# Two cross-attention and feed-forward layers on one core: a written-out order with one query stream, and layer 1's reciprocal row sums spread through DRAM

**Profile.** One profiled execution on the slowest core, in us unless ns is written; L12 is line 12 of the kernel. 1 busy time (PEld: TensorE's weight loads), 2 busy tenths in 40 slices (PEclk: granted clock), 3 DMA queues, 4 the chain that ended last, 5 costly groups with the idle time before them and its releaser, 6 DMA issues.

```text
span 3782.0 us, 50720 instructions
## 1 busy us (share of the span) xinstructions
PE 3584.5 (95%) x16896; PEld 2804.7 (74%) x16896; DVE 1948.3 (52%) x2504; ACT 1767.7 (47%) x2487; POOL 1179.2 (31%) x591
## 2 busy tenths in 40 slices
PE   8999999899999999999889999998999999999998
PEld 7666678787787787787676656786877877877876
DVE  5666212455455455455556663124554554554555
ACT  3678522454354454454236785224543544544542
POOL 5688743111111111111256887431111111111112
PEclk9999999999999999999999999999999999999999
DMA  5111334202002002000251113342021020021002
GB/s 176 42 43 29 101 115 137 78 29 68 29 29 67 29 29 67 29 29 28 74 176 44 41 29 101 115 137 78 29 68 29 29 67 29 29 67 29 29 28 73
DMA packets 187100, 231.86 MB, mean 61 GB/s; under 512 B 19728, under 2 KB 128272, under 8 KB 186832
## 3 DMA queue, kind: packets, MB, share of 16 engines
q1 hardware_dynamic: 186832, 228.36, 19.2%
HBM read 181.64 MB, written 33.82 MB: 57 GB/s over the span
## 4 chain that ended last, share of the span: by engine, by line
issue 71%; POOL 27%; PE 1%; POOLq 0%; DVE 0%; ACT 0%; DVEq 0%
POOL pl L1308 10%; POOL gl L1308 9%; POOL qwl L1308 4%; POOL cl L1308 2%; POOL act L1369 0%; PE ps L672 0%; PE ps L673 0%; PE ps L674 0%; POOL x L1395 0%; POOL rstd L1322 0%; POOL vw L1340 0%; POOL kp L1349 0%; POOLq L1311 0%; PE ps L738 0%; POOL vx L1341 0%
## 5 line engine op out<-in xcount | busy, mean ns | idle before, releaser
L1066 ACT ACTIVATE ph<-ps 128x512 fp32r<-128x512 f32 x768 | 457.1, 598 | 811.3 <-PE ps L813 811.3
L1308 POOL TENSOR_TENSOR gl<-graw,gh 128x1024 fp32r<-128x1024 f32 (+1 forms) x204 | 420.7, 2063 | 1177.5 <-ACT gh L1066 1177.5
L1444 DVE TENSOR_TENSOR pl<-ps,ph 128x512 fp32r<-128x512 f32 x768 | 520.9, 685 | 391.3 <-ACT ph L1066 391.3
L1658 DVE TENSOR_REDUCE nmax<-ps 128x1 f32<-128x1536 f32 x256 | 449.8, 1757 | 388.6 <-PE ps L674 388.6
L1308 POOL TENSOR_TENSOR qwl<-qraw,qwh 128x1024 fp32r<-128x1024 f32 x64 | 152.4, 2381 | 1271.6 <-ACT qwh L1066 1271.6
L1066 ACT ACTIVATE gh<-graw 128x1024 fp32r<-128x1024 f32 (+1 forms) x204 | 188.5, 924 | 674.3 <-PE ps L674 632.6
L1308 POOL TENSOR_TENSOR pl<-e,ph 128x1024 fp32r<-128x1024 f32 x192 | 454.2, 2382 | 94.2 <-ACT ph L1150 93.2
L813 PE MATMUL ps<-ident,e 128*128 128x128 f32 x3072 | 457.4, 272 | 5.9 <-ACT e L1237 5.7
L813 PEld LDWEIGHTS ps<-ident,e 128*128 128x128 f32 x3072 | 380.0, 141 | 107.5 <-ACT e L1237 11.2
L1237 ACT ACTIVATE e<-ps,nmax 128x1536 f32<-128x1536 f32 x256 | 394.2, 1540 | 89.6 <-DVE nmax L1658 89.6
L1519 DVE TENSOR_REDUCE half<-ps 128x1 f32<-128x512 f32 x512 | 344.7, 687 | 116.1 <-PE ps L761 113.5
(11 more groups left out here) (179 smaller groups left out, 6477.0 us busy)
## 6 DMA issues: line engine op xcount, KB each, us to landing
graw<-in_wo_dram SPq DMA_DIRECT2D x80, 512.0 KB, 3.3
qraw<-in_wq_dram SPq DMA_DIRECT2D x64, 512.0 KB, 4.1
craw<-in_ctxT_dram SPq DMA_DIRECT2D x32, 512.0 KB, 3.7
graw<-in_w_kv_dram SPq DMA_DIRECT2D x48, 256.0 KB, 2.7
graw<-in_wq_dram SPq DMA_DIRECT2D x16, 512.0 KB, 4.5
qp<-qh SPq DMA_DIRECT2D x128, 64.0 KB, 2.0
graw<-in_wbase_dram SPq DMA_DIRECT2D x16, 512.0 KB, 3.4
graw<-in_w_kv_dram SPq DMA_DIRECT2D x16, 512.0 KB, 3.8
```

Source lines behind the costliest of these rows:

```text
L1066: return sc.activation(o, i, ACT.Copy, scale=scale)
L1308: return po.tensor_tensor(o, i, h.bitcast(F32), ALU.subtract)
L1444: return v.tensor_tensor(o, i, h.bitcast(F32), ALU.subtract)
L1658: v.tensor_reduce(nmax[:, j % 2, t:t + 1], ps[:, s_bank(j, t):s_bank(j, t) + 3, :].rearrange("p a n -> p (a n)"), X, ALU.max, negate=True) ...
```

**Old kernel.**

| what | before |
|---|---|
| median of 3 runs | 3783.33 us |
| profiled execution, its own time | 3783.91 us |
| its span in the profile | 3782.0 us |
| DVE busy, ACT busy, POOL busy | 1948.3, 1767.7, 1179.2 us |
| 256 matrix transposes of the reciprocals (PE) and 64 copies after them (ACT) | in each batch 128 and 32 |
| stretch 900 to 1880 us (layer 1 attention, batch 0, most of it): PE busy | 937.12 of 980 us |
| stretch 1880 to 1990 us (end of batch 0's last product, start of batch 1): PE busy | 93.12 of 110 us |
| stretch 2800 to 3782 us (layer 1 attention and last stage, batch 1): PE busy, mean granted clock | 935.06 of 982 us, 0.99 |

**Reference program.**

```python
x = x + L0_xattn(layernorm(x), ctx)   # 32 heads of 32, 8 key/value heads, 1024 keys from ctx, rmsnorm weight
x = x + L0_ffn(layernorm(x))          # base 1024x1024 plus 8 rank-16 experts, top 2
x = x + L1_xattn(layernorm(x), ctx)   # 32 heads of 128, 4 key/value heads, 1536 keys
x = x + L1_ffn(layernorm(x))          # 64 rank-8 experts, top 16

# L1_xattn
hs = concat([context, latents], axis=1)
q = latents @ Wq                      # [512, 4 groups x 8 heads x 128]
k = hs @ Wk; v = hs @ Wv              # [1536, 4 x 128]
attn = softmax(q @ k.T / sqrt(128))   # 512 x 1536 for each of 32 heads
out = (attn @ v) @ Wo
```

**Modification.** All loops over batches and groups are written out. Layer 1's query heads form one stream over all 32 heads of a batch: heads 0 and 1 of the next group are projected within heads 6 and 7 of the group before, and head 2 among the first score tiles of its group. The reciprocals go from `rinv` to a DRAM tensor `inv1s` and come back broadcast over 128 partitions into `rb1`; the transposes, the copy and their semaphores are gone, and the scaling reads `rb1` at a stride of four elements. The first query tiles of a batch are loaded and split earlier; keys and values have separate semaphores; keys' last 512 columns of group 0 are staged in place instead of through DRAM. The next batch's first two weight and context tiles are loaded before the batch's output is stored. In layer 0, the sums, folds, inverses and the split of the maxima stand at other places in the streams, and the high half of that split is made by VectorE instead of ScalarE.

```diff
@@ -428,16 +436,17 @@
                 def wq1_tile(n):
                     return wq1.rearrange("(c p) n -> p c n", p=P)[:, :, ds(n * P, P)]
-                def load_ctx(pas, c):
+                def load_ctx(pas, c, of=b):
                     if c >= 2:
-                        wait(ctx_lo, b * (2 * DC) + (pas * DC + c - 1))
-                    sp.dma_start(craw[:, c % 2, :], ctxT[ds(b, 1), c * P:(c + 1) * P, :].rearrange("a p s -> p (a s)")).then_inc(ctx_landed[c % 2], 16)
+                        wait(ctx_lo, of * (2 * DC) + (pas * DC + c - 1))
+                    sp.dma_start(craw[:, c % 2, :], ctxT[ds(of, 1), c * P:(c + 1) * P, :].rearrange("a p s -> p (a s)")).then_inc(ctx_landed[c % 2], 16)
                 for c in range(DC):
-                    load_g(G_KV0 + c, rows(w_kv0, c, 0, 512), 512)
-                    load_ctx(0, c)
+                    if b == 0 or c >= 2:
+                        load_g(G_KV0 + c, rows(w_kv0, c, 0, 512), 512)
+                        load_ctx(0, c)
                     if c == 1:
...
@@ -555,13 +564,14 @@
                         store_sum(g - 1, 3)
                         load_sums(g - 1)
                     next_q(g, 1)
+                    store_sum(g, 0)
                     if g > 0:
                         store_inverses(g - 1)
-                        load_inverses(g - 1)
-                    store_sum(g, 0)
                     if more:
                         pack_max(g + 1)
-                    else:
+                    if g > 0:
+                        load_inverses(g - 1)
+                    if not more:
                         load_g(G_WO0 + 2, rows(wo0, 2))
                         load_g(G_WO0 + 3, rows(wo0, 3))
...
+                load_q(head1(b, 0, 0), wq1_tile(0))
                 load_g(G_KV1, rows(w_kv1, 0))
                 load_g(G_KV1 + 1, rows(w_kv1, 1))
                 for i in range(8):
                     store(ST_V1 + i, A_V1 + i, v1_dst(0, i), v1_dst(1, i))
                 load_g(G_KV1 + 2, rows(w_kv1, 2))
                 load_g(G_KV1 + 3, rows(w_kv1, 3))
-                load_q(head1(b, 0, 0), wq1_tile(0))
                 wait_stores(ST_V1, ST_KV1)
                 load_k1(0, 0, S)
                 load_v1(0, 0, C0)
                 for c in range(4, DC):
                     load_g(G_KV1 + c, rows(w_kv1, c))
-                for i in range(8):
+                load_q(head1(b, 0, 1), wq1_tile(1))
+                for i in range(1, 8):
                     if i < 4:
                         store(ST_KV1 + i, A_KV1 + i, k1_dst(0, i, S), k1_dst(1, i, S))
                     else:
                         store(ST_KV1 + i, A_KV1 + i, v1_dst(0, C0 + i - 4), v1_dst(1, C0 + i - 4))
-                wait(*stored(b, ST_KV1))
-                load_k1(0, S, S1)
-                wait_stores(ST_KV1, NST)
...
-                def head_weights(h, more):
-                    for j in range(1, R1):
+                def load_head(h, j):
+                    if h * R1 + j < H1:
                         load_q(head1(b, h, j), wq1_tile(h * R1 + j))
-                    for c in range(DC):
-                        if c == 4 and more:
-                            load_q(head1(b, h + 1, 0), wq1_tile((h + 1) * R1))
+                def load_wo1(h, c):
+                    load_g(G_WO1 + c, wo1[ds(h * (R1 * HD1) + c * P, P), :], extra=h * DC)
+                def store_inv1(u, j):
+                    wait(rinv_done, u + 1)
+                    sp.dma_start(inv1s[ds(u, 1), :].rearrange("a (p t) -> p (a t)", p=P), rinv[:, j % 2, :]).then_inc(inv1_stored, 16)
+                def load_inv1(u):
+                    wait(act_done, u + 1)
+                    wait(inv1_stored, u * 16 + 16)
+                    sp.dma_start(rb1[:, :], inv1s[ds(u, 1), :].to_broadcast([P, T])).then_inc(rb1_landed, 16)
+                for h in range(KV1):
+                    load_wo1(h, 0)
+                    load_wo1(h, 1)
+                    if h == 0:
+                        load_head(h, 2)
+                    for j in range(R1):
+                        load_head(h, j + 3)
+                        store_inv1(unit1(b, h, j), j)
+                        load_inv1(unit1(b, h, j))
+                        if j == R1 - 2 and h + 1 < KV1:
                             wait(s_ready, tile1(b, h + 1, 0, 0))
                             load_k1(h + 1, 0, S)
                             load_k1(h + 1, S, S1)
-                            wait(p_used, chunk1(b, h + 1, 0, 0) + NUSED)
-                            load_v1(h + 1, 0, C0)
-                            load_v1(h + 1, C0, C1)
-                        load_g(G_WO1 + c, wo1[ds(h * (R1 * HD1) + c * P, P), :], extra=h * DC)
-                with sp.Fori(0, KV1 - 1) as h:
-                    head_weights(h, True)
-                head_weights(KV1 - 1, False)
+                    for c in range(2, 4):
+                        load_wo1(h, c)
+                    if h + 1 < KV1:
+                        wait(p_used, chunk1(b, h + 1, 0, 0) + NUSED)
+                        load_v1(h + 1, 0, C0)
+                        load_v1(h + 1, C0, C1)
+                    for c in range(4, DC):
+                        load_wo1(h, c)
                 for c in range(DC):
                     load_g(G_Z + c, rows(aw, c, 0, N1), N1)
                 for c in range(ZB):
                     load_g(G_BW + c, rows(bw, c))
+                if b + 1 < B:
+                    wait(p_used, chunk1(b, KV1 - 1, R1 - 1, C1 - 1) + (1 + NUSED))
+                    for c in range(2):
+                        load_g(G_KV0 + c, rows(w_kv0, c, 0, 512), 512, 0, b + 1)
+                        load_ctx(0, c, b + 1)
                 for t in range(TT):
                     wait(acc_evac, b * NACC + (A_BW + 2 * t + 3))
                     sp.dma_start(out[ds(b, 1), t * P:(t + 1) * P].rearrange("a p d -> p (a d)"), x[:, t, :]).then_inc(out_stored, 16)
...
@@ -796,9 +833,8 @@
                         pe.wait_ge(q_lo, head1(b, h, j) + 2)
-                        pe.wait_ge(qt_lo, head1(b, h, j) + 1)
-                        if j >= 3:
-                            pe.wait_ge(rb_done, unit1(b, h, j) - 1)
+                        if h > 0 or j > 1:
+                            pe.wait_ge(qt_lo, head1(b, h, j) + 1)
                     for c in cs:
                         mm = mm3(ps[:, q_bank(j), :], qwh[:, c, :], qwl[:, c, :], xh[:, c, :], xl[:, c, :], c == 0, c == DC - 1)
...
-                    pe.wait_ge(ready, count)
-                    for t in range(TT):
-                        tr = pe.transpose(ps[:, bank, t * P:(t + 1) * P], src(t), ident[:, :])
-                    tr.then_inc(rb_ready, 1)
                 def scores0(g, j, u):
...
-                with pe.Fori(0, KV1) as h:
+                for h in range(KV1):
+                    def emptied1(k):
+                        pe.wait_ge(acc_evac, b * NACC + (h - 1) * 8 + (A_WO1 + k + 2))
                     def scores1(j, t):
                         a = tile1(b, h, j, t)
+                        if j == 0 and t < 2:
+                            emptied1(3 * t + 2)
+                        if j == 0 and t == 0:
+                            pe.wait_ge(k1_landed, b * (14 * 16) + (2 + 4 * h) * 16)
...
                     def pv1(j, c):
                         if c == 0:
+                            if j == 0:
+                                pe.wait_ge(v1_landed, (b * KV1 + h + 1) * 64)
+                                emptied1(PVB)
                             pe.wait_ge(act_done, unit1(b, h, j) + 1)
                         pe.wait_ge(p_lo, chunk1(b, h, j, c) + (1 + NPT))
                         mm3(ps[:, PVB, :], v1h[:, c, :], v1l[:, c, :], ph1[:, c % PT1, :], pl1[:, c % PT1, :],
                             c == 0, c == C1 - 1).then_inc(p_used, 1)
-                    pe.wait_ge(acc_evac, b * NACC + h * 8 + (A_WO1 - 3))
-                    q_project(h, 0, list(range(DC)))
-                    pe.wait_ge(kv_landed, b * (KV1 * KVL) + h * KVL + KVL)
-                    pe.wait_ge(acc_evac, b * NACC + h * 8 + (A_WO1 + 1))
-                    scores1(0, 0)
-                    scores1(0, 1)
-                    q_project(h, 1, [0, 1])
-                    scores1(0, 2)
-                    q_project(h, 1, [2, 3])
-                    scores1(0, 3)
-                    q_project(h, 1, [4, 5, 6, 7])
+                    if h == 0:
+                        emptied1(TB1[0])
+                        q_project(h, 0, list(range(DC)))
+                        scores1(0, 0)
+                        emptied1(QB)
+                        q_project(h, 1, [0, 1])
+                        scores1(0, 1)
+                        q_project(h, 1, [2, 3])
+                        scores1(0, 2)
+                        q_project(h, 1, [4, 5, 6, 7])
+                        scores1(0, 3)
+                    else:
+                        scores1(0, 0)
+                        scores1(0, 1)
+                        emptied1(QB)
```

(162 more changed lines are left out.)

**After the run.** Faster: a run takes 0.84% less time than it did.

The changed kernel takes 3750.8 us (median of 4 runs, 3748.25 to 3752.0) beside 3782.61 us before in the same measurement: ratio 0.9916, 95% interval 0.9899 to 0.9933. That is 31.8 us faster, against 59 us predicted and outside the predicted range. The profiled execution took 3752.0 us, with a span of 3750.2 us.

A forecast was written before the change was run, and what follows sets the result against it. The prediction took TensorE as the bound, busy 3584.5 of 3782 us. Its terms, 38 + 10 + 8 + 7 + 5 - 9 = 59 us saved, gave 3724 us, 8 times in 10 between 3700 and 3746.

The forecast's parts named there:

- The 38 us for the transposes: Layer 1 heads: removing 256 reciprocal transposes from TensorE, 38.4 us of busy time, saves all 38 us.
- The DRAM way is hidden: Each layer 1 head: reciprocals' store and broadcast load take some 4 to 6 us, hidden within more than 20 us.
- 10 us at the second batch's start: Second batch's first context chunk no longer queues behind the first batch's end: 10 of 13.9 us taken back.
- 8.2 us for the first query weights: First query weights split before the key and value banks are emptied: 8.2 us saved for both batches.
- 5 us for the evacuated query: TensorE's waits for the evacuated query, 10.7 us, halve: 5 us saved.
- 7.1 us for the values: Values awaited only before the value products: 7.1 us saved.
- Nothing for the halves of the probabilities: TensorE's waits for the probability halves `pl`: the prediction's sum held no term for them.
- 9 us lost at the starts of groups: Six later groups: one projection covers first row maxima and exponentials, four score tiles end right before needed; 1.5 us lost each.
- Layer 0 as nothing: Layer 0's shifted sums and folds were counted as no gain and no loss.
- The strongest way to be slower: Reciprocals late behind weight loads in one queue: 2 us in each of 64 heads, 128 us, giving 3852; slower 0.03.

**Why the prediction was wrong.**

**The 38 us for the transposes: wrong, and the main miss.** The prediction took the 256 transposes' 38.4 us of busy time as time saved, because TensorE is busy 95% of the span and never stood in front of them. It did stand right behind them. At a head's end the next score tile waits for the last exponential of the next head, 1.76 us of row maximum on VectorE and 1.54 of exponential on ScalarE after the tile before it. Between the two score tiles TensorE has only three chunks of transposes and value products. The reciprocals' transposes filled part of that gap. Without them the wait grew from 0.31 to 0.67 us, as much as their spacing of 0.36, and the head takes 28.4 us in place of 28.5. (That spacing also makes 38 too much by itself: the 64 groups of four hold 64 x 0.36 = 23 us of the stream.) With the DRAM way alone in the old order the kernel took 3786.1 us, 1.0015 of before; with the transposes put back into the changed kernel it took 3744.6 (ratio 0.9905 against the changed kernel's 0.9916). The main cause of the measured 31.8 us is therefore the new order and not the removal of the transposes: with them still in TensorE's stream the change took 36 us off (3780.8 to 3744.6), and their removal gave nothing in either order. In the profiles of the kernel before and of this variant, half of the gain is standing time (197.5 to 177.5 us, 8 of them between the batches), and half is a shorter busy time of the same 16896 matmuls at the same mean clock of 0.986 (3584.5 to 3564.3), whose cause no run separates.

**The gap is a chain, and its slack was in ScalarE's order.** With the query weights' split and one copy moved out of the exponential's way, and nothing else, the changed kernel took 3707.8 us, and its wait for exponentials fell from 67.2 to 34.3 us. This shows that the head boundary was paced by that chain and not by TensorE's own work. Putting the transposes into that kernel cost 7.4 us. They are worth something only once the wait behind them is short.

**The DRAM way is hidden: right.** Store and load land in a median of 1.4 and 3.7 us and no engine stands for them. The change has a small cost that I had not priced: the scaling, reading its factors at a stride of four, takes 1081 ns in place of 680, and in the old order TensorE's waits for it rose from 3.8 to 10.6 us; in the new order they are 2.2.

**10 us at the second batch's start: right.** From the end of batch 0's layer 1 attention to the first score of batch 1's layer 0, 196.8 us became 188.1, so 8.7 us. **8.2 us for the first query weights: right**, 0.7 is left. **5 us for the evacuated query: about right**, its waits fell by 7.7. **7.1 us for the values: wrong.** Their row is gone, but the same place now stands 3.51 us for the exponential.

**Nothing for the halves of the probabilities: wrong, in the other direction.** TensorE's waits for these halves (`pl`) fell from 30.4 to 9.0 us. At the ends of groups there were eight of some 1.72 us. With projections of the next group's heads in heads 6 and 7 six of them are gone, and the last group of each batch, which has no such projections, still stands 1.3: some 11 us, which I had left out of the sum. The other eight, of 2.08 us at the starts of groups, are no such gain: the wait for the exponential took their place.

**9 us lost at the starts of groups: mechanism right, size wrong.** All eight starts stand 3.52 us with nothing behind the fourth score tile, because the next score tile asks for all four exponentials. Swapping that tile with half a projection in the six later ones took the changed kernel to 3715.6 us, about 31 us less, of which 16.8 are this wait. The mis-sized term is the 1.5 us per group; the wait measures 3.52, and what the swap took off it 2.8 in wait and about 5 in time (31 / 6). Beside the kernel before, though, the six starts lost nothing: there they stood 1.50 us for the evacuated query and 2.08 for the halves, 3.58 together.

**Two costs that no term held.** GpSimd now splits query weights for the next group ahead of the output weights, and TensorE stands 1.88 us before six output products; with the order reversed the kernel took 3727.9 us, about 21 less. And the clock: at a mean of 0.981, with only the levels 1.0 and 0.5 (2.4 and 1.2 GHz) granted, 3.8% of 3750 us, or 142 us, ran at 1.2 GHz in the profiled execution, against 2.8% of 3782, or 106 us, before. Those 36 more cost at most half of that, 18 us, and by the 0.983 and 0.984 of the other executions only about half as much. All five variants made from the changed kernel, each with less standing than it, had 0.985 to 0.990 in their profiles. The busy time of the same 16640 matmuls tells part of the split: 3551.3 us in the changed kernel, 22.5 less with the swap at the starts of groups and 13.4 less with GpSimd's order reversed, beside 14.0 and 10.0 less of standing. Slower matmuls at the lower clock fit this, but no run changed the clock by itself, so the split between wait and clock stays an estimate.

**Layer 0 as nothing: right in the sum.** The stretch of its attention took 352.7 us before and 351.1 after in batch 0, and 353.2 and 353.3 in batch 1. What its longer single waits (0.90 to 1.84 us) and a clock of 0.96 in place of 0.98 cost was made up within it.

The strongest way to be slower, reciprocals arriving late, did not happen.

**What to carry to other kernels.**

Work taken off the busiest engine is saved only where the next thing in its stream is ready. Look at the wait right behind the removed instructions, and if one is there, trace its chain; here the saving lay in ScalarE's order, not in TensorE's work. When in-order streams are rearranged, check in every engine what now stands ahead of an urgent instruction; one split of weights too early on GpSimd cost about 21 us. Busy shares don't show any of this: TensorE read 95% before, after, and in the kernel with the earlier exponential, 73 us faster than before.

**What the runs showed of the hardware.**

Short standing of TensorE costs more than itself. The output product of group 2 in batch 0 is the same work in all kernels. In the changed kernel TensorE began it after 1.87 us of standing for GpSimd; with GpSimd's order reversed it had no such wait. These rows are one third of that product's matmuls (ns min/median/max, then first and last start in us) in the changed kernel and in the other:

```profile
L709 PE MATMUL ps<-gh,ah x64: 389/389/763, 1484.4 to 1528.9; 128*128 128x512 f32 x64
```

```profile
L709 PE MATMUL ps<-gh,ah x64: 389/389/393, 1477.5 to 1520.3; 128*128 128x512 f32 x64
```

From first to last start 44.5 us against 42.8, behind the wait and not counting it, and single matmuls of 763 ns against at most 393. The granted clock from 1485 to 1530 us of the changed kernel was 0.97. In layer 0's attention it shows more often: in the changed kernel the granted clock fell to 0.5 right behind nine of ten waits of 1.84 us (188 to 190 us, for one, behind the wait that ended at 186.25), and in the kernel before it stayed at 1.0 behind all twelve of 0.90 us. The Trainium skill ("TensorE: Matmul & The Clock Gate", Part 1) says that the array's clock drops to 1.2 GHz when it has been idle and returns with activity; the traces agree in direction, and they show drops behind single waits of 1.84 us, though not behind each.

A float32 operand of 128x512 read at a stride of 16 bytes made VectorE's product take 1081 ns against 680 with unit stride. The Trainium skill ("SBUF — State Buffer", Door 1: The DMA port swizzle) says that SBUF is read in lines of 16 bytes and that each crossing to a new line pays; the two rows of durations agree with it.
